# Second expert network of the last layer: first listed group's norm and transposition moved into the first network's last body

## What was changed

In Ml all four bodies now have the transposition and the high and low parts at their end. The norm in the last one (after step 5) is that of the first listed group of Mv. A body of Mv no longer begins with a norm and a transposition; it has those of the group that follows, in the same places as a body of Ml, whether such a group exists or not. The plan has room for a further group with places of 0 and a validity of 0. The numbers of the listed tiles are read by VectorE for the norm, after step 5, and again after step 10 for the additions, ahead of the low parts.

```diff
-        N_Q3, N_C, N_M = 4 + 28 * 3 + 20, 0, 28 * 3 + 22
+        N_Q3, N_C, N_M = 4 + 28 * 3 + 20, 0, 28 * 4
...
-                def body(b, n, m, last):
+                def body(b, n, m):
                     up(0, n, m)
                     pe.wait_ge(x_done, xd0[ph] + b * T)
                     for j in range(1, HT):
                         up(j, n, m)
                         down(j - 1, n)
-                    if not last:
-                        TR(ph, n + 2 * HT, m + 2 * HT, xn0[ph] + b + 1, spare=2)
+                    TR(ph, n + 2 * HT, m + 2 * HT, xn0[ph] + b + 1, spare=2)
                     down(HT - 1, n)
 
                 if e == "l":
-                    with pe.Fori(0, B - 1) as b:
-                        body(b, start + b * 28, start, False)
-                    body(B - 1, start + (B - 1) * 28, start, True)
+                    with pe.Fori(0, B) as b:
+                        body(b, start + b * 28, start)
                 else:
-                    with pe.Fori(0, pe.value_load(v_plan[0:1, 2 * B * T:], min_val=1, max_val=B)) as i:
-                        n = start + i * 28
-                        TR(ph, n, start, xn0[ph] + i + 1, spare=2)
-                        body(i, n + 6, start + 6, True)
+                    with pe.Fori(0, pe.value_load(v_plan[0:1, 2 * B * T + T:], min_val=1, max_val=B)) as i:
+                        body(i, start + i * 28, start)
...
-                    if not last:
-                        norm_hi(xT, n + 2 * HT, m + 2 * HT, g, 2)
+                    norm_hi(xT, n + 2 * HT, m + 2 * HT, g, 2)
...
-                def body(b, n, m, last):
+                def finish(b, n, m, tile):
+                    norm_lo(xT, n + 2 * HT, m + 2 * HT, g, 2)
+                    dve.wait_ge(y_done, y0[ph] + b * HT + HT)
+                    for t in range(T):
+                        if e == "v" and t:
+                            dve.wait_ge(x_done, xd0[ph] + b * T + t)
+                        dve.sem_inc(dve_passed, 1)
+                        nc.vector.tensor_tensor(tile(t), y_psum[:, t, :], tile(t), ALU.add).then_inc(x_done, 1)
+
+                def body(b, n, m):
                     for j in range(HT):
                         hidden(n, m, j)
-                        if j == HT // 2 and not last:
+                        if j == HT // 2:
                             norm_rms(b + 1, e)
...
+                    finish(b, n, m, lambda t: tile_of(b, t))
+
+                def listed_tiles(i):
+                    tiles = [dve.value_load(v_plan[0:1, bass.ds(B * T + i * T + t, 1)], min_val=0, max_val=B * T - 1)
+                             for t in range(T)]
+                    return tiles, lambda t: x[:, bass.ds(tiles[t], 1), :].rearrange("p o d -> p (o d)")
+
+                def listed_norm(i):
+                    tiles, tile = listed_tiles(i)
                     for t in range(T):
                         step(nc.vector.tensor_tensor(v_mask[:, t:t + 1], vis[:, 1, bass.ds(tiles[t], 1)],
-                                                     v_valid[:, bass.ds(entries[t], 1)], ALU.mult))
+                                                     v_valid[:, bass.ds(i * T + t, 1)], ALU.mult))
                     statistics(tile, 1e-6, True)
+                    settle()
                     step(nc.vector.tensor_tensor(v_mask[:], v_mask[:], rs[:], ALU.mult))
...
-                    norm_lo(xT, n, start, g, 2)
+
+                def listed(i):
+                    n = start + i * 28
                     for j in range(HT):
-                        hidden(n + 6, start + 6, j)
-                    dve.wait_ge(y_done, y0[ph] + i * HT + HT)
...
+                        hidden(n, start, j)
+                        if j == HT // 2:
+                            dve.wait_ge(x_done, xd0[ph] + i * T)
+                            dve.sem_inc(dve_passed, 1)
+                            listed_norm(i + 1)
+                    finish(i, n, start, listed_tiles(i)[1])
 
                 dve.wait_ge(x_done, xd0[ph])
                 if e == "l":
-                    loop(B - 1, NORM_RMS + 1 + T - 1, lambda b: body(b, start + b * 28, start, False))
-                    body(B - 1, start + (B - 1) * 28, start, True)
+                    loop(B - 1, NORM_RMS + 1 + T - 1, lambda b: body(b, start + b * 28, start))
+                    b, n = B - 1, start + (B - 1) * 28
+                    for j in range(HT):
+                        hidden(n, start, j)
+                        if j == HT // 2:
+                            dve.wait_ge(x_done, xd0[ph] + b * T)
+                            listed_norm(0)
+                    finish(b, n, start, lambda t: tile_of(b, t))
```

More of the change, by code:

```diff
@@ L88, in build @@
         wrs = sb("wrs", [P, 2, T])
-        v_plan = sb("v_plan", [P, 2 * B * T + 1], I32)
-        v_valid = sb("v_valid", [P, B * T])
+        v_plan = sb("v_plan", [P, 2 * B * T + T + 1], I32)
+        v_valid = sb("v_valid", [P, B * T + T])
         v_mask = sb("v_mask", [P, T])
@@ L220, in build @@
         n_s = {"A1": 8 * B, "A2": 8 * B}
-        n_xn = {"G": 1, "A1": 4, "A2": 4, "F1": 4, "F2": 4, "Q3": 4, "A3": 4, "C3": 4, "Ml": 3, "Mv": 4}
+        n_xn = {"G": 1, "A1": 4, "A2": 4, "F1": 4, "F2": 4, "Q3": 4, "A3": 4, "C3": 4, "Ml": 4, "Mv": 4}
         seq0, y0, s0, xn0, xd0 = {}, {}, {}, {}, {}
@@ L1412, in body @@
                         nc.scalar.activation(mT[0][:], mf[:], ACT.Copy).then_inc(act_out, 1)
-                    if not last:
-                        norm_hi(xT, n + 2 * HT, m + 2 * HT, g, 2)
+                    norm_hi(xT, n + 2 * HT, m + 2 * HT, g, 2)
                 if e == "l":
-                    with act.Fori(0, B - 1) as b:
-                        body(b, start + b * 28, start, False)
-                    body(B - 1, start + (B - 1) * 28, start, True)
+                    with act.Fori(0, B) as b:
+                        body(b, start + b * 28, start)
                 else:
                     act.wait_ge(counted, 3)
[L1422 to L1425, removed]
+                    with act.Fori(0, act.value_load(v_plan[0:1, 2 * B * T + T:], min_val=1, max_val=B)) as i:
+                        body(i, start + i * 28, start)
             for dst, src in ((ident[:], t_in["ident"]), (par[:], t_in["params"]), (gates[:], t_in["gates"]),
@@ L2121, in listed @@
                             ins.then_inc(xn_ready, 1)
-                    norm_lo(xT, n, start, g, 2)
+                def listed(i):
+                    n = start + i * 28
                     for j in range(HT):
-                        hidden(n + 6, start + 6, j)
-                    dve.wait_ge(y_done, y0[ph] + i * HT + HT)
[L2126 to L2130, removed]
+                        hidden(n, start, j)
[4 more added lines that the diff above has]
+                    finish(i, n, start, listed_tiles(i)[1])
                 dve.wait_ge(x_done, xd0[ph])
                 if e == "l":
-                    loop(B - 1, NORM_RMS + 1 + T - 1, lambda b: body(b, start + b * 28, start, False))
-                    body(B - 1, start + (B - 1) * 28, start, True)
+                    loop(B - 1, NORM_RMS + 1 + T - 1, lambda b: body(b, start + b * 28, start))
[6 more added lines that the diff above has]
+                    finish(b, n, start, lambda t: tile_of(b, t))
                 else:
-                    groups = dve.value_load(v_plan[0:1, 2 * B * T:], min_val=1, max_val=B)
+                    groups = dve.value_load(v_plan[0:1, 2 * B * T + T:], min_val=1, max_val=B)
                     loop(groups, T + NORM_RMS + 1 + T - 1, listed)
@@ L2172, in _ @@
                         lambda: nc.vector.tensor_tensor(work, row(key), entry, ALU.is_equal),
-                        lambda: nc.vector.tensor_reduce(v_valid[:], work, AX, ALU.add),
+                        lambda: nc.vector.tensor_reduce(v_valid[:, 0:B * T], work, AX, ALU.add),
                         lambda: nc.vector.tensor_tensor(work, work, number, ALU.mult),
@@ L2177, in _ @@
                         lambda: nc.vector.tensor_copy(v_plan[:, B * T:2 * B * T], rank),
-                        lambda: nc.vector.tensor_reduce(key[:, 0:1], v_valid[:].rearrange("p (g t) -> p t g", t=T)[:, 0, :],
+                        lambda: nc.vector.tensor_reduce(key[:, 0:1], v_valid[:, 0:B * T].rearrange("p (g t) -> p t g", t=T)[:, 0, :],
                                                         AX, ALU.add),
-                        lambda: nc.vector.tensor_scalar(v_plan[:, 2 * B * T:], key[:, 0:1], 1.0, None, ALU.max)):
+                        lambda: nc.vector.memset(v_plan[:, 2 * B * T:2 * B * T + T], 0),
+                        lambda: nc.vector.memset(v_valid[:, B * T:], 0.0),
+                        lambda: nc.vector.tensor_scalar(v_plan[:, 2 * B * T + T:], key[:, 0:1], 1.0, None, ALU.max)):
                 step(ins())
```

## The computation

```python
def rms_norm(x, w):
    xf = x.astype(jnp.float32)
    var = jnp.mean(xf * xf, axis=-1, keepdims=True)
    return (w * (xf * jax.lax.rsqrt(var + EPS))).astype(x.dtype)

def expert_mask(tt):                       # a token of type 1 followed by one of type 1
    vm = jnp.zeros(tt.shape, dtype=bool)
    return vm.at[:, :-1].set((tt[:, :-1] == 1) & (tt[:, 1:] == 1))
...
mi = rms_norm(hidden_states, ln_post_attn_w)
v_out = jax.nn.silu(mi @ v_gate) * (mi @ v_up) @ v_down     # 512 -> 1376 -> 512
l_out = jax.nn.silu(mi @ l_gate) * (mi @ l_up) @ l_down
hidden_states = hidden_states + jnp.where(vm, v_out, l_out)
```

## Where the time went without the edit

| what | value |
|---|---|
| median of 3 runs | 3043.73 us |
| the profiled execution's own time | 3045.11 us |
| its span on the core | 3043.3 us |
| TensorE matmul busy (PE) | 2713.8 us, 89% |
| VectorE busy (DVE) | 1631.8 us, 54% |
| ScalarE busy (ACT) | 810.6 us, 27% |
| GpSimd busy (POOL) | 719.6 us, 24% |
| mean granted TensorE clock | 0.942 |
| PE busy from 2740 to 2830 us (in Ml) | 89.78 of 90 us, 398 matmuls |
| PE busy from 2915 to 2925 us (between Ml and Mv) | 0.00 of 10 us |
| PE busy from 2950 to 2960 us (in Mv) | 10.00 of 10 us, 45 matmuls |

### Profiler output for the unedited kernel

One profiled execution on the slowest core, in us unless ns is written; L12 is line 12 of the kernel. 1 busy time (PEld: TensorE's weight loads), 2 busy tenths in 40 slices (PEclk: granted clock), 3 DMA queues, 4 the chain that ended last, 5 costly groups with the idle time before them and its releaser, 6 DMA issues.

```text
span 3043.3 us, 39056 instructions
## 1 busy us (share of the span) xinstructions
PE 2713.8 (89%) x12882; PEld 2222.8 (73%) x12883; DVE 1631.8 (54%) x3534; ACT 810.6 (27%) x1720; POOL 719.6 (24%) x840
## 2 busy tenths in 40 slices
PE   6988999989999998999998886888888769999977
PEld 5867777777887777777876675777776557888866
DVE  4577676433347676433245664776777873332221
ACT  3222222111112222111111213764763231111111
POOL 7310000700030002600032005443443445000620
PEclk9988899999999999999999998999999779999989
DMA  6300000300010001200012337332330002000201
GB/s 223 134 18 8 14 14 25 91 14 0 0 45 21 14 13 46 83 1 0 0 55 77 104 104 212 112 92 75 110 92 16 15 14 73 0 0 0 80 25 56
DMA packets 153585, 157.73 MB, mean 52 GB/s; under 512 B 45056, under 2 KB 94848, under 8 KB 153472
## 3 DMA queue, kind: packets, MB, share of 16 engines
q1 hardware_dynamic: 106400, 115.91, 12.8%
q10 hardware_dynamic: 46944, 40.34, 4.1%
q0 software_dynamic: 128, 0.13, 0.0%
HBM read 117.01 MB, written 39.32 MB: 51 GB/s over the span
## 4 chain that ended last, share of the span: by engine, by line
PE 63%; DVE 14%; issue 10%; POOL 7%; ACT 3%; DMA 1%; ACTq 1%; POOLq 0%; DVEq 0%
PE ring L569 13%; PE ring L571 12%; PE ring L570 12%; PE y_psum L569 8%; PE y_psum L570 8%; PE y_psum L571 8%; POOL p L508 6%; PE ring L591 1%; DVE x L1564 1%; DVE pT_lo L1470 1%; DVE pr L1689 1%; DVE qT_lo L1472 1%; DVE oT_lo L1470 1%; DVE sc L1707 1%; DVE sm L1685 1%
## 5 line engine op out<-in xcount | busy, mean ns | idle before, releaser
L476 POOL TENSOR_SCALAR wa_hi<-stage 128x512 fp32r<-128x512 f32 x154 | 98.9, 642 | 1697.1 <-PE ring L571 1206.6
L1804 DVE CAST hT_hi<-hf 128x512 fp32r<-128x512 f32 x128 | 68.1, 532 | 437.8 <-ACT hf L1267 437.8
L569 PE MATMUL ring<-xT_hi,wa_hi 128*128 128x512 f32 x732 | 289.7, 396 | 11.0 <-DVE xT_lo L1657 7.1
L571 PE MATMUL ring<-xT_hi,wa_lo 128*128 128x512 f32 x732 | 287.6, 393 | 0.0
L570 PE MATMUL ring<-xT_lo,wa_hi 128*128 128x512 f32 x732 | 287.1, 392 | 0.0
L508 POOL TENSOR_TENSOR p<-p,rec 128x128 f32<-128x128 f32 (+3 forms) x256 | 183.8, 720 | 244.5 <-DVE rec L1899 242.1
L1267 ACT ACTIVATE hf<-ring 128x512 f32<-128x512 f32 x128 | 76.5, 598 | 590.6 <-PE ring L571 571.1
L478 POOL TENSOR_TENSOR wa_lo<-stage,wa_hi 128x512 fp32r<-128x512 f32 x154 | 204.2, 1326 | 12.9
L569 PEld LDWEIGHTS ring<-xT_hi,wa_hi 128*128 128x128 f32 x732 | 139.0, 190 | 45.6 <-DVE xT_lo L1657 7.4
L1329 ACT ACTIVATE p<-ring,nm 128x128 f32<-128x128 f32 (+3 forms) x256 | 134.8, 527 | 117.1 <-DVE nm L1894 113.7
L571 PEld LDWEIGHTS ring<-xT_hi,wa_lo 128*128 128x128 f32 x732 | 138.7, 189 | 29.8
(11 more groups left out here) (321 smaller groups left out, 7307.1 us busy)
## 6 DMA issues: line engine op xcount, KB each, us to landing
stage<-in_weights SPq DMA_DIRECT2D x228, 256.0 KB, 2.6
q<-scratch_q SPq DMA_DIRECT2D x128, 128.0 KB, 2.7
k<-scratch_k SPq DMA_DIRECT2D x128, 128.0 KB, 2.8
x<-in_x ACTq DMA_DIRECT2D x4, 1024.0 KB, 7.1
scratch_v<-v_out_hi ACTq DMA_DIRECT2D x16, 256.0 KB, 2.1
scratch_v<-v_out_lo ACTq DMA_DIRECT2D x16, 256.0 KB, 2.3
scratch_q<-qk_out_hi ACTq DMA_DIRECT2D x16, 256.0 KB, 2.4
scratch_q<-qk_out_lo ACTq DMA_DIRECT2D x16, 256.0 KB, 2.8
```

The lines of the kernel that those rows point to most:

```text
L476: nc.gpsimd.tensor_scalar(hi, stage[:, n % STAGES, :], 1.0, 1.0, ALU.mult, ALU.mult).then_inc(w_hi, 1)
L569: nc.tensor.matmul(o, l[0], r[0], start=first, stop=False)
L571: return nc.tensor.matmul(o, l[1], r[0], start=False, stop=last)
```

## Timing with the edit

The edit hardly moved the run time (-0.38%).

The changed kernel takes 3035.18 us (median of 22 runs, 3026.01 to 3050.04). The kernel before, run 22 times beside it, takes 3048.38 us (3030.02 to 3061.36). The ratio is 0.9962 with a 95% interval of 0.9944 to 0.9981, so the change saves 0.38% or 11.6 us (about 6 to 17 us); the two medians alone lie 13.2 us apart. Single runs of one kernel lie some 25 to 30 us apart, so what follows is read from the traces, one execution of each kernel, in the stretch where the change acts. I call it the tail: from the start of the last four transposes ahead of Ml's last body to the end of the span. It was 3043.3 - 2814.03 = 229.3 us (the earlier trace rows has its start).

The account below looks back on a forecast made before the run. TensorE was taken to bound the kernel where the change acts, left only between Ml and Mv by the chain of waits. Terms -21.0 - 1.9 + 0.7 + 1 + 4.3 + 0.5 = -16.4 us gave 3027 us, 3019 to 3036 in 8 of 10.

Parts of the forecast that it names:

- the pause between the networks: Between Ml's last down matmul and Mv's first matmul: 21.0 us of VectorE work and transposes move under other work, -21.0 us.
- the slow matmuls behind the pause: Start of Mv: about ten matmuls at granted clock 0.50, 0.43 us each against 0.23 us later, become fast, -1.9 us.
- transposes ahead of the first network's last down product: End of Ml: three quarters of the transposes fall into the low part's wait, 0.66 us stand behind it, +0.7 us.
- TensorE's read of the group count between two bodies: Between two bodies: TensorE's own read of the group count was estimated to add 1 us.
- tile reads, and low parts for a group that does not exist, ahead of the last additions: End of Mv: reads, low parts and additions take 10.4 us in place of 6.4 us; +4.3 us in the sum.
- the norm after step 5, in two bodies, with the slow matmuls behind it: After step 5: some 12 us of VectorE with about as much slack, up to 1 us in each body; +0.5 us.
- The rival: Without the pause, clock cut to 0.8 for Mv's 94 us, costing 23 us: 3050 us; no chance of its own given.

Follow-up runs that it names:

- run 22: Not a label but a count: the kernel before, without the change, was run 22 times beside the changed kernel; median 3048.38 us (3030.02 to 3061.36).

## Looking back

### Why the prediction was right in direction and too large

The kernel became faster because a pause of 21.0 us on TensorE between the two expert networks is gone. Moving the norm alone left 6.45 us of it; with the transposition moved too, the first product of the second network follows the last of the first with no gap. It became faster by 11.6 us (interval about 6 to 17), or 12.3 us in the last part of the traces (from the end of the first network's third body on), and not by the 16.4 us of the forecast. The main cause is that VectorE's small operations in the moved norm wait for GpSimd, which splits weights at that time. That stalls TensorE for 5.16 us, and the matmuls behind the stall, at a lowered clock, cost 2 us more. With the splits held back during the norm the stall was 0.84 us, the clock stayed at 1.00, and the last part was 6.3 us shorter (210.6 against 216.9 us). The measured time, 3035.18 us, is within the forecast range of 3019 to 3036 us. That is partly luck: the stalls took 7.4 us more than was put down for them, and charges that were too high gave 3.6 us of it back.

Term by term (us, minus is faster; measured in that last part, from start to start of the matmuls; so counted, the pause of 21.0 us cost 21.1 us more than the usual 0.22 us from one matmul to the next):

| term of the forecast | forecast | measured |
|---|---|---|
| the pause between the networks | -21.0 | -21.1 |
| the slow matmuls behind the pause | -1.9 | -2.0 |
| transposes ahead of the first network's last down product | +0.7 | +0.4 |
| TensorE's read of the group count between two bodies | +1.0 | 0.0 |
| tile reads, and low parts for a group that does not exist, ahead of the last additions | +4.3 | +2.0 |
| the norm after step 5, in two bodies, with the slow matmuls behind it | +0.5 | +7.9 |
| in none of these places | | +0.5 |
| sum | -16.4 | -12.3 |

- **The step that failed** is the sentence that the norm after step 5, "some 12 us of VectorE, has about as much slack" and may show up to 1 us. The slack is 10.2 us. The norm takes 10.95 us in the second network's body, which showed 0.73 us, but 15.4 us in the first network's last body, which showed 5.16 us and 2 us more for ten slow matmuls behind it (5.16 + 0.73 + 2.0 = 7.9). The 12 us fit the norm in the pause between the networks, and there GpSimd was through with the weights (its last split ended at 2914.41 us, the norm's first operation started at 2917.63 us); in the last body it is not.
- **That it is GpSimd and not the place** is shown from both sides. Without splits in that place the gap on VectorE, from the low part of step 5 to the product of step 6, fell from 15.4 to 10.5 us with the same code. With eight pairs of the same two GpSimd operations added in the other body, where none ran, its gap grew from 10.95 to 18.1 us and the stall from 0.73 to 7.88 us. In both bodies an operation on 128x4 elements that met a subtraction of GpSimd took 1.13 us, and 0.16 us where GpSimd was idle.
- **The trace of the kernel before held the sign.** Its windows show GpSimd (the fifth busy time) idle from 2600 to 2800 us, in bodies whose norm hides well, and 55.7 us busy from 2800 to 2900 us, all of it behind 2817 us, in the last body:

```profile
2600.00:2700.00 100.00, 99.78 (x442) 81.34 (x441) 27.84 (x58) 18.35 (x29) 0.00 (x0) 1.00 0.00 0
2700.00:2800.00 100.00, 99.79 (x442) 81.40 (x441) 28.34 (x58) 18.35 (x29) 0.00 (x0) 1.00 0.00 0
2800.00:2900.00 100.00, 99.78 (x443) 81.35 (x442) 22.36 (x32) 16.50 (x27) 55.73 (x54) 1.00 0.24 69
```

  It splits the second network's weights there, as the first network's slots come free. The same norm code is not the same cost when it moves beside another engine's work.
- The Trainium skill, "SBUF — State Buffer", section "SBUF: two separate sides", says that VectorE and GpSimd share one port pair by an exclusive lock, that VectorE needs it in a two-port mode, or with two SBUF inputs while the GpSimd operation reads SBUF, and that the later one waits for the whole of the other. The trace agrees both ways: nt<-rs,var, with two SBUF inputs, ended with the GpSimd subtraction it had met (2878.91 + 1.13 against 2878.73 + 1.29), and a GpSimd subtraction that started at 2870.36 us, under a VectorE operation running until 2870.96 us, took 1.76 us instead of 1.29 us. The product mf, with one input in PSUM, took 0.69 us also where it started under a subtraction (2907.74 us, in the first network's last body, under one that ran from 2907.18 to 2908.47 us).
- **The end of the kernel** was over-charged. I took 4 us for four reads of tile numbers from an idle stretch of 4.58 us, which also held the read of the group count and the start of the loop. They took 2.27 us, so the last additions end 2.0 us later in relation to the last low part, not 4.3 us. The forecast's own parts (10.4 us in place of 6.4 us) give 4.0 us, so 0.3 us of the 4.3 us had no source. Left out of the second network altogether, the work for the missing group gave 2.7 us back.
- **The transposes** were charged by the 0.66 us of their record. As records overlap, they move the last down product by 0.4 us (from the start of step 10's low part to that of the last down matmul, 3.38 us before and 3.76 us after); the other twelve run where TensorE stood idle for 1.57 us before.
- **The read of the group count** on TensorE (1 us in the forecast) does not show: the first product follows the last down product at 0.23 us.
- **The rival** of the forecast was a clock cut over the whole second network, giving 3050 us. It did not come: from 2923 to 3018 us, the whole of that network, the granted clock is 1.00. The clock did fall, but ahead of it, behind the stall in the first network's last body that the forecast had not seen.

### What to carry to other kernels

When work moves from a pause into a busy body, take its duration from a place where the same neighbours run, not from the pause: read the other engines' busy time in the window it will land in, and which of its instructions share something with them. Compute the slack of the landing place as well; here 10.2 us of VectorE work fit, and what was above it stalled TensorE (0.73, 5.16 and 7.88 us for gaps of 10.95, 15.4 and 18.1 us). A background task that is early, as the weight splits were, can be held back over such a stretch with one wait: that gave 6.3 us, beside the 12.3 us of the change itself.

### What the runs showed of the hardware

- A chain of tiny VectorE operations lost most beside GpSimd: one of 0.16 us that met a 128x512 subtraction of 1.29 us took up to 1.15 us, while BATCH_NORM_STATS2 on the same data (one SBUF input) kept 2.46 us for four and the four additions from PSUM kept 2.48 us. The xn operation (x by a column of v_mask, 4 times 128x512) went from 1.80 to 2.90 us where GpSimd's pairs were added under it.
- TensorE's clock: it stayed at 1.00 behind idle stretches of 0.73, 0.84 and 1.5 us, and fell behind 4.54, 5.16, 7.88 and 15.62 us, each time to matmuls 0.43 us apart (a mean of 0.70, 0.61, 0.54 and 0.50 in the window of 5 us with the first of them). Seven to ten matmuls were slow, which cost 1.5 to 2.1 us; the stall of 5.16 us cost about 7 us with them.
- Four register reads of VectorE from SBUF with what belongs to them left it idle for 2.23 to 2.58 us, in the norms and ahead of the last additions.
